# Moving the input transposes behind the down-projection in a sliced mixture-of-experts loop

**Profiler page.** One profiled execution on the slowest core, in us unless ns is written; L12 is line 12 of the kernel. 1 busy time (PEld: TensorE's weight loads), 2 busy tenths in 40 slices (PEclk: granted clock), 3 DMA queues, 4 the chain that ended last, 5 costly groups with the idle time before them and its releaser, 6 DMA issues.

```text
span 751.7 us, 12006 instructions
## 1 busy us (share of the span) xinstructions
PE 611.7 (81%) x4672; PEld 333.3 (44%) x4672; DVE 454.3 (60%) x927; ACT 404.0 (54%) x514; POOL 119.0 (16%) x132
## 2 busy tenths in 40 slices
PE   3978996889999998597999999976599967049990
PEld 1436775345788885142222222222333326038870
DVE  7999999874887876775130033046914576105785
ACT  4721110743777777635899998962556526014430
POOL 0100000660000003102000000000420000642764
PEclk9997998999999999887999999988899987559995
DMA  6008001100000004206600000000452100261631
GB/s 200 0 3 160 19 5 56 72 0 1 1 0 1 1 0 159 117 28 191 202 29 1 25 25 8 21 8 1 167 196 99 43 28 1 67 214 53 201 120 35
DMA packets 33404, 48.11 MB, mean 64 GB/s; under 512 B 13884, under 2 KB 20028, under 8 KB 32540
## 3 DMA queue, kind: packets, MB, share of 16 engines
q1 hardware_dynamic: 29332, 36.26, 15.2%
q0 software_dynamic: 3632, 10.90, 4.4%
q10 hardware_dynamic: 384, 0.20, 0.1%
HBM read 34.80 MB, written 10.34 MB: 60 GB/s over the span
## 4 chain that ended last, share of the span: by engine, by line
PE 53%; DVE 24%; issue 8%; ACT 7%; DMA 3%; POOL 3%; SPq 1%; ACTq 0%; POOLq 0%; DVEq 0%
PE banks L1408 5%; ACT work L1440 4%; PE banks L240 4%; PE banks L241 4%; PE banks L242 4%; PE banks L1647 4%; PE banks L1394 3%; PE banks L1657 3%; DVE work L312 2%; PE banks L1465 2%; PE banks L1469 2%; DVE work L311 2%; PE banks L1384 2%; PE banks L1484 2%; POOL x_sorted L1736 2%
## 5 line engine op out<-in xcount | busy, mean ns | idle before, releaser
L1440 ACT ACTIVATE work<-banks 128x1536 f32<-128x1536 f32 x96 | 133.1, 1462 | 9.8 <-PE banks L1394 9.5
L1526 DVE COPY arena<-banks 128x512 f32<-128x512 f32 (+2 forms) x40 | 23.4, 584 | 115.5 <-PE banks L1408 82.2
L1408 PE MATMUL banks<-work,arena 128*32 128x512 f32 x576 | 77.6, 614 | 0.0
L927 ACT ACTIVATE arena<-banks,w_m_b 128x512 f32<-128x512 f32 x64 | 44.1, 689 | 29.6 <-PE banks L242 29.6
L990 DVE TENSOR_TENSOR arena<-arena,banks 128x512 f32<-128x512 f32 x64 | 43.9, 688 | 18.9 <-ACT arena L927 18.5
L240 PE MATMUL banks<-half 128*128 128x512 f32 x128 | 52.3, 408 | 1.2 <-DVE half L903 1.2
L1394 PE MATMUL banks<-half 32*128 32x512 f32 x288 | 48.6, 499 | 3.8 <-ACT work L1440 2.7
L241 PE MATMUL banks<-half 128*128 128x512 f32 x128 | 49.9, 390 | 0.0
L242 PE MATMUL banks<-half 128*128 128x512 f32 x128 | 49.9, 390 | 0.0
L1070 POOL TENSOR_TENSOR half<-work,half 128x512 fp32r<-128x512 f32 x10 | 14.0, 1402 | 223.3 <-ACT half L1254 223.3
L1516 ACT ACTIVATE work<-banks 128x688 f32<-128x688 f32 (+1 forms) x48 | 35.5, 739 | 24.1 <-PE banks L1469 23.9
(11 more groups left out here) (283 smaller groups left out, 1266.5 us busy)
## 6 DMA issues: line engine op xcount, KB each, us to landing
half<-q_parts SPq DMA_DIRECT2D x32, 256.0 KB, 3.9
q_parts<-half SPq DMA_DIRECT2D x16, 256.0 KB, 3.9
arena<-in_rope SPq DMA_DIRECT2D x2, 1536.0 KB, 8.4
arena<-arena SPq DMA_DIRECT2D x48, 64.0 KB, 2.1
half<-k_parts SPq DMA_DIRECT2D x16, 128.0 KB, 3.2
x_sorted<-in_empty SPq DMA_DIRECT2D x1, 1950.0 KB, 14.3
arena<-x_sorted SPq DMA_DIRECT2D x15, 130.0 KB, 3.9
w_m_w<-in_m_w SPq DMA_DIRECT2D x1, 1280.0 KB, 5.4
```

Source lines behind the costliest of these rows:

```text
L927: act.activation(hid[(n + 1) % 3], bank[(n + 1) % 3][:, :], ACT.Silu, bias=m1_b1[:, kb:kb + 1])\
L1408: ins = pe.matmul(bank[6 + o % 2][32 * kv:32 * kv + 32, :], vt[0][:, NQT * b + kt, kv, :], ring(4 * u + kv, 1), start=(kt == 0), stop=(kt ...
L1440: act.activation(ring(3 * m, 3).rearrange("p (k c) -> p k c", k=3), banks[:, b:b + 3, :], ACT.Exp, scale=HD ** -0.5).then_inc(exp_done, 1)
```

**Old kernel.**

| what | value |
|---|---|
| median of 3 runs | 753.54 us |
| profiled execution, its own time | 753.47 us |
| span in the profile | 751.7 us |
| TensorE busy | 611.7 us (81%) |
| VectorE busy | 454.3 us (60%) |
| ScalarE busy | 404.0 us (54%) |
| GpSimd busy | 119.0 us (16%) |
| TensorE in 680 to 700 us | 19.57 of 20 us, granted clock 1.00 |
| TensorE in 700 to 720 us | 19.69 of 20 us, granted clock 1.00 |

**Computes.**

```python
x = hidden_states.reshape(-1, h)                 # (2048, 128)
route = jax.nn.sigmoid(x @ Wr + br)              # (2048, 8)
max_prob = jnp.max(route, axis=1, keepdims=True)
max_ind = jnp.argmax(route, axis=1)
out = jnp.zeros_like(x)
for e in range(n_experts):
    mask = (max_ind == e)[:, None].astype(x.dtype)
    y = jax.nn.gelu(x @ W1[e], approximate=False) @ W2[e]   # 128 -> 512 -> 128
    out = out + mask * y
out = out * max_prob
...
x = _layernorm(x + _L1_ffn_ref(x, ...), axis=-1)
```

**Change tried.** TensorE's order in the loop is changed; no other engine's program is. The second slice is turned in before the first `up`, and in the loop `turn_in(j + 2)` moves from between `up(j + 1)` and `down(j)` to the end of the iteration, directly ahead of the next iteration's `up`.

```diff
             turn_in(0)
+            turn_in(1)
             up(0)
-            turn_in(1)
             for j in range(NSL):
                 if j + 1 < NSL:
                     up(j + 1)
-                if j + 2 < NSL:
-                    turn_in(j + 2)
                 down(j)
                 if j >= 1:
                     turn_out(j - 1)
+                if j + 2 < NSL:
+                    turn_in(j + 2)
             turn_out(NSL - 1)
```

**Effect.** New time over old: 1.0103, so slower.

The kernel after takes 761.55 us (median of 4, 760.32 to 763.1) against 753.78 us before (median of 4, 753.47 to 754.4): 7.8 us slower, ratio 1.0103 with a 95% interval of 1.0083 to 1.0124. A second set of runs gave 759.93 us (median of 4, 758.88 to 763.14) against 753.48 us (median of 20, 750.75 to 756.14): 6.45 us slower, ratio 1.0087 [1.0060, 1.0113]. The profiled execution of the page, which is not among the first four, took 757.71 us, with a span of 755.9 us. That is 4.2 us above the span before, and less than the medians differ, because its loop over slices began 1.76 us earlier (first `turn_in` at 665.80 us, before at 667.56).

A forecast was written before the change was run, and what follows sets the result against it. TensorE was taken to bound the expert loop: at 4.55 us a slice, `turn_out(11)` comes near 730.9 us, 5.2 us late, with the same tail after it. That takes 753.5 us to 758.8 us, range 756.3 to 761.3.

The forecast's parts named there:

- The main cause: Expert loop: transposes, ScalarE's copy and `up(j+2)` stand back to back, so TensorE idles until the copy is out.
- The added time per slice: Each loop slice costs TensorE about 0.47 + 0.16 = 0.63 us more, near 4.55 us instead of 3.89.
- lost overlap: Input transposes ahead of the products: pipelining lost, 0.38 us for 0.22, so 0.16 us more per slice.
- slower restart: TensorE's products after each idle: named without its own size, bringing a slice near 4.55 us.
- The credit for time already lost to weight loads: Late in the loop: weights about 4.35 us after issue already cost time, so `turn_out(11)` slips 5.2 us, not 7.6.
- The tail: After `turn_out(11)`: VectorE needs the same tail in both kernels, so the delay of `turn_out(11)` counts.
- The start: Before the loop: `turn_in(1)` leaves the path between the first two products; third slice's products at about 677.2 us, not 677.46.

**Why the forecast had the right cause and was too small.**

**The main cause.** The loss comes from TensorE waiting in every slice for ScalarE to copy the rows that were just transposed, because the transposes now stand directly ahead of the products that read the copy. A slice takes 4.63 us of TensorE's time where it took 3.89 undisturbed, and 0.47 us of that is idle. With the loop's order changed alone the kernel took 760.04 us, the full change beside it 759.93 and the kernel before 753.48. With the transposes in the same late place, but working one slice further ahead into a third buffer, so that in the loop no products read the copy made just ahead of them, it took 753.08 us, and a slice was back at 3.89 us until weights came late. With the transposes of the result (0.22 us) put between the input's transposes and the products, the idle was 0.26 us, a slice took 4.41 us and the kernel 758.05, against 753.29 for the kernel before beside it. So the place costs nothing that can be told; the missing distance between the copy and its reader does.

**The added time per slice: right in kind, and this step failed in size.** The forecast took 0.47 us of idle and 0.16 us of lost overlap, both of which came out, and added only 0.03 us for a slower restart, which gave 4.55 us a slice. The trace has 4.63 us in every slice. The term that was mis-sized is the restart: after the idle, the first-layer products take 1.83 us until the next ones start, and not 1.73. The kernel before already showed it: behind an idle of 0.43 us they took 1.80 us (697.53 to 699.33). Over eleven slices the 0.08 us make 0.9 us. From the third slice's products to the transposes of the twelfth slice's result, `turn_out(11)`, it is 54.49 us, where 53.7 was forecast and 48.19 had been: 6.30 us of loss.

**The credit for time already lost to weight loads: right in size, read from a row that does not show it.** The forecast took it that the old loop lost time late on to weights that came only 4.35 us after their issue, and that the slower loop would not. Before, the loop's average was 4.05 us against 3.89 undisturbed, 1.7 us over eleven slices. The load that the forecast named, the last one, had landed 4.0 us after its issue and delayed nothing; the loads issued at 693.24 and 705.00 us landed after 4.2 and 4.8 us, and TensorE stood idle for 0.43 and 0.26 us before the products that need them. After, the last weights are asked for 7.57 us ahead of use, and every period is the same. When the copy was hidden again by the third buffer, waits of that kind came back (0.90 us before the products at 716.16 us, with weights that took 5.5 us to land), and the same segment took 48.81 us.

**The tail: right.** From `turn_out(11)` to the end it is 25.93 us after and 26.05 us before.

**The start: this step left out a wait.** Turning in the second slice ahead of the first products was booked as a gain of 0.3 us. It was booked without the load of that slice's rows, which had ended when they were needed before, and now has not. TensorE waited 1.31 us for them in one trace of the changed kernel and 3.41 us in another, and the stretch up to the third slice's products took 9.68 and 13.26 us, against 9.90 before. So the gain came out in one trace (0.22 us) and turned into a loss of 3.4 us in the other. In that stretch the DMA engines are full (in the second trace a share of 0.99 at 357 GB/s in the window of the wait), with the rows of eight slices and five loads of weights under way. From issue to landing the eight loads of rows took 7.3 us in the median of the first trace and 9.9 us in the second. The Trainium skill ("DMA: Bandwidth & Descriptors", section "Issuing engines are not separate DMA queues") says that transfers started by different engines run on the same 16 DMA engines and interleave. By that rule the weights that GpSimd asks for take a part of the same engines from the rows that SyncE asks for. The trace agrees in so far as the share is full while the rows are late; that the weights are what delays them is not shown, as no run took them away.

In the trace with the longer wait TensorE also stayed longer at the lower of its two clocks. The granted clock is 0.50, that is 1.2 GHz, when the loop begins after some 30 us without work. The first 16 products took 4.79 us in the first trace, where the clock was 0.92 from 670.2 to 672.9 us, and 6.26 us in the second, where it was still 0.57 from 675 to 678 us and 1.00 only behind that. The Trainium skill ("TensorE: Matmul & The Clock Gate", section "What's actually happening") gives 1.2 GHz as the clock of an idle array, and the trace agrees. Over many executions what the early turn costs is small: moved alone it gave 754.12 us against 753.48, ratio 1.0012 with an interval of 0.9993 to 1.0031.

**The range: too narrow.** It ended at 761.3 us, and the first measured median was 761.55 us, the second 759.93. The restart alone, put right, moves the forecast of 758.8 by 0.9 us to 759.7, near the second median and 1.9 us under the first. The three runs of the kernel before that were known then lay within 0.9 us of each other; twenty later ones of the same kernel spread from 750.75 to 756.14 us. The loop has no fixed start either: in the seven traces its first input transposes begin between 665.80 and 669.38 us, set by work that the change doesn't touch. Counted from there to the end, the trace after is 90.10 - 84.14 = 5.96 us longer than the trace before. The 1.8 us between that and the first measured difference of 7.8 stay open: a wait for the second slice's rows as long as in the second trace, and the spread of four runs, are both large enough.

**What to carry to other kernels.**

In an in-order queue a hand-over to another engine and back is hidden only by what stands between the producer and the reader. Count what stands there: here 1.95 us of other work hid a copy of 0.38 us completely, with 0.22 us of work between a slice cost 0.52 us more, with none 0.74 us more, and one more buffer bought the distance back with the transposes in the same late place. An instruction moved ahead also brings its own inputs forward, so look up when their loads land before booking a gain.

**What the runs showed of the hardware that was not expected.**

- A TensorE queue that restarts after only 0.26 or 0.47 us of idle still pays some 0.10 us beyond it: 1.83 us from the start of eight matmuls of 128x256 to the next ones, against 1.73 us in an unbroken queue. In the kernel before it was 1.80 us behind an idle of 0.43 us.
- Idles of 0.47 us once per 4.63 us did not lower the granted clock: it was 1.00 from 680 to 734 us in the first trace of the changed kernel and from 681 to 738 us in the second.
- The same load of a slice's rows came 1.31 us late in one execution and 3.41 us in another, while the DMA engines were full.
